# Taking the word table's normalization behind its first layer, with three smaller moves in the message rounds

### Which function is being tuned?

```python
V, C, D, N_ROUNDS, WIN = (64, 8, 128, 3, 4)
def _ln(x, g, b):
    mu = jnp.mean(x, axis=-1, keepdims=True)
    var = jnp.mean((x - mu) ** 2, axis=-1, keepdims=True)
    return (x - mu) * jax.lax.rsqrt(var + EPS) * g + b
...
h = emb[chunks] + pos[None, None, :, :]
local = h + _mlp2(_ln(h, lln_g, lln_b), lw1, lb1, lw2, lb2)
summ = local.mean(axis=2) @ pool_w + pool_b
...
hmsg = summ
for _ in range(N_ROUNDS):
    nbr = hmsg[:, idx]
    self_e = jnp.broadcast_to(hmsg[:, :, None, :], nbr.shape)
    msgs = _mlp2(jnp.concatenate([self_e, nbr], -1), msg_w1, msg_b1, msg_w2, msg_b2)
    agg = (msgs * valid[None, :, :, None]).sum(axis=2) / count[None, :, None]
    upd = _mlp2(jnp.concatenate([hmsg, agg], -1), upd_w1, upd_b1, upd_w2, upd_b2)
    hmsg = _ln(hmsg + upd, mln_g, mln_b)
bc = hmsg @ bc_w + bc_b
combined = (local + bc[:, :, None, :]).reshape(Bv, padded_T, D)[:, :Tv, :]
logits = _ln(combined, fln_g, fln_b) @ head_w
```

### Which lines change?

- The centring matrix `center` (identity minus 1/128) is made on DVE from the identity and no longer loaded with the constants. PE multiplies the words by it directly, right behind the transposes. DVE applies the gain only, and the first layer runs on centred, not yet scaled words.
- The row factors 1/sqrt(var) are spread over the partitions by two small matmuls for each half, copied to SBUF by DVE, and multiplied into the first layer's result by DVE; GELU reads that product. The norm's bias goes through the first layer by two one-column matmuls into `word_bias`.
- The seven filling matmuls between the transposes and the first layer are gone, and the residual rows of the words stand where PE's other inputs are not there yet.
- The bias of the state rows is added to the state on GpSimd (`h_ub`) in rounds 0 and 1, in place of one matmul by `ub_bc` in each of them and one in the constants.
- The first part of the centring of the attention weights (512 columns) moves from ahead of round 1 to ahead of round 2; the copies and splits behind it move with it, and splits of expert weights take their places.
- Repeated waits are taken out at one place (eleven of them become one, ahead of the first state) and put in at five others.

```diff
-            keep_warm(6, 6, 512, True)
-
+            pe.wait_ge(s("center_ready"), 1)
+            for g in range(2):
+                mm(PS[:, 4 * g, 0:256], center, htab[:, 2 * g:2 * g + 2, :].rearrange("p k n -> p (k n)")
+                   ).then_inc(s("centred_words"), 1)
             table_rows_of_words(0)
             table_rows_of_words(1)
-            keep_warm(6, 1, 512, True)
-
-            for k in range(4):
-                pe.wait_ge(s("xt_ready"), k + 1)
-                nc.tensor.transpose(PS[:, 4 * (k // 2), k % 2 * P:(k % 2 + 1) * P], xt[:, k, :], ident).then_inc(s("xtT"), 1)
-                if k >= 2:
-                    table_rows_of_words(k)
-
-            pe.wait_ge(s("ld_mlp"), 16)
-            for k in range(2):
+
+            def word_factors(g):
+
+                pe.wait_ge(s("rstd_t"), g + 1)
+                for k in range(2):
+                    i = mm(PS[:, factor_bank(g), k * P:(k + 1) * P],
+                           rstd["t"][:, 2 * g + k:2 * g + k + 1].broadcast_to([P, P]), ident)
+                i.then_inc(s("factor_mm"), 1)
+
+            def words_first_layer(k):
+
                 pe.wait_ge(s("lnT_ready"), k + 1)
                 for f in range(2):
                     mm(PS[:, mlp_bank(f, k), 0:256], tw[:, T_L1 + f * P:T_L1 + (f + 1) * P], lnT[:, k * 256:(k + 1) * 256]
                        ).then_inc(s("mlp1"), 1)
+
+            pe.wait_ge(s("ld_small"), 16)
+            pe.wait_ge(s("ld_mlp"), 16)
+            for f in range(2):
+                i = mm(PS[:, local_bank(0), 256 + f:257 + f], tw[:, T_L1 + f * P:T_L1 + (f + 1) * P], tb[:, B_LB:B_LB + 1],
+                       start=False)
+            i.then_inc(s("word_bias_mm"), 1)
+            word_factors(0)
+            words_first_layer(0)
+            word_factors(1)
+            words_first_layer(1)
             for k in range(2):
+                if k == 1:
+                    table_rows_of_words(2)
+                    table_rows_of_words(3)
...
-                mm(PS[:, B_ROW, 2:3], center, ub_bc[:, 0:1])
...
             for r in range(ROUNDS - 1):
-                mm(PS[:, B_ROW, 0:DT], ub_bc[:, :], center, stop=False)
                 if r == 1:
                     update_map_product()
-                    centre_attention_weights(0)
                     pe.wait_ge(s("h_ready"), 2)
                 else:
                     pe.wait_ge(s("bx_ready"), 1)
                 mm(PS[:, B_AGG, 0:NCHUNK], tw[:, T_UA:T_UA + P], hT[:, :], stop=False)
-                mm(PS[:, B_ROW, 0:DT], hT[:, :], center, start=False, stop=False)
+                pe.wait_ge(s("h_ub"), r + 1)
+                mm(PS[:, B_ROW, 0:DT], hT_ub, center, stop=False)
...
-            centre_attention_weights(1)
+            centre_attention_weights(0)
             pe.wait_ge(s("h_ready"), 3)
             mm(PS[:, B_AGG, 0:NCHUNK], tw[:, T_UA:T_UA + P], hT[:, :], stop=False)
+            centre_attention_weights(1)
             aggregate(2)
...
+            act.wait_ge(s("factor_ready"), 2)
             for k in range(2):
                 for f in range(2):
-                    act.wait_ge(s("mlp1"), 2 * k + f + 1)
-                    a(g1[:, f, k * 256:(k + 1) * 256], PS[:, mlp_bank(f, k), 0:256], ACT.Gelu,
-                      bias=tb[:, B_L1 + f:B_L1 + f + 1]).then_inc(s("g1_ready"), 1)
+                    act.wait_ge(s("scaled"), 2 * k + f + 1)
+                    a(g1[:, f, k * 256:(k + 1) * 256], g1[:, f, k * 256:(k + 1) * 256], ACT.Gelu,
+                      bias=word_bias[:, f:f + 1]).then_inc(s("g1_ready"), 1)
...
-            again("locb_ready", 2, 11)
+            act.wait_ge(s("locb_ready"), 2)
...
             lag_gelus(1)
-            act.wait_ge(s("wa_centred"), 1)
-            a(wa_hi[:, 0:W_CUT], centred(0), ACT.Copy, scale=SW).then_inc(s("wa_high"), 1)
             w1_high(0)
+            w1_high(1)
             update_gelu(1)
...
             lag_gelus(2)
+            act.wait_ge(s("wa_centred"), 1)
+            a(wa_hi[:, 0:W_CUT], centred(0), ACT.Copy, scale=SW).then_inc(s("wa_high"), 1)
             act.wait_ge(s("wa_centred"), 2)
             a(wa_hi[:, W_CUT:W_P], centred(W_CUT), ACT.Copy, scale=SW)
             a(wa_hi[:, W_R:W_END], wa[:, W_R:W_END], ACT.Copy, scale=SW).then_inc(s("wa_high"), 1)
-            w1_high(3)
+            update_gelu(2)
             w1_high(4)
-            update_gelu(2)
-            w1_high(5)
             state_square(2, state_row_bank(0), 0)
             state_square(3, state_row_bank(1), 1)
+            w1_high(5)
...
+            v.tensor_scalar(center, ident, -1.0 / DT, None, ALU.add).then_inc(s("center_ready"), 1)
+
+            def words_gain(k):
+                dve.wait_ge(s("centred_words"), k + 1)
+                v.tensor_scalar(lnT[:, k * 256:(k + 1) * 256], PS[:, 4 * k, 0:256], tb[:, B_LG:B_LG + 1], None, ALU.mult
+                                ).then_inc(s("lnT_ready"), 1)
+
+            def factors_copy(g):
+                dve.wait_ge(s("factor_mm"), g + 1)
+                v.tensor_copy(factors[:, 256 * g:256 * g + 256], PS[:, factor_bank(g), 0:256]).then_inc(s("factor_ready"), 1)
+
+            def words_scaled(k, f):
+                dve.wait_ge(s("factor_ready"), 2 * k + 1)
+                dve.wait_ge(s("mlp1"), 2 * k + f + 1)
+                cols = slice(k * 256, (k + 1) * 256)
+                tt(g1[:, f, cols], PS[:, mlp_bank(f, k), 0:256], factors[:, cols], ALU.mult).then_inc(s("scaled"), 1)
+
...
-            for k in range(4):
-                dve.wait_ge(s("rstd_t"), k // 2 + 1)
-                v.tensor_scalar(xt[:, k, :], word_row(k), mv["t"][:, k, 0:1], rstd["t"][:, k:k + 1],
-                                ALU.subtract, ALU.mult).then_inc(s("xt_ready"), 1)
...
-            for k in range(2):
-                dve.wait_ge(s("xtT"), 2 * k + 2)
-                v.tensor_scalar(lnT[:, k * 256:(k + 1) * 256], PS[:, 4 * k, 0:256], tb[:, B_LG:B_LG + 1],
-                                tb[:, B_LB:B_LB + 1], ALU.mult, ALU.add).then_inc(s("lnT_ready"), 1)
+            words_gain(0)
+            words_gain(1)
+            factors_copy(0)
+            dve.wait_ge(s("word_bias_mm"), 1)
+            tt(word_bias[:, :], PS[:, local_bank(0), 256:258], tb[:, B_L1:B_L1 + 2], ALU.add).then_inc(s("factor_ready"), 1)
+            words_scaled(0, 0)
+            words_scaled(0, 1)
+            factors_copy(1)
+            words_scaled(1, 0)
+            words_scaled(1, 1)
...
             w1_low(0)
-            dve.wait_ge(s("wa_high"), 1)
-            v.scalar_tensor_tensor(wa_lo[:, 0:W_CUT], centred(0), SW, wa_hi[:, 0:W_CUT], ALU.mult, ALU.subtract)
+            w1_low(1)
             transposed_state(1)
-            w1_low(1)
+            w1_low(2)
...
             for r in range(ROUNDS):
+                if r < ROUNDS - 1:
+                    pool.wait_ge(s("ub_ready"), 1)
+                    pool.wait_ge(s("h_ready"), r + 1)
+                    g.tensor_scalar(hT_ub, hT[:, :], ub_col[:, :], None, ALU.add).then_inc(s("h_ub"), 1)
                 power("u", r + 1, slice(0, 1))
```

More of the change, by code:

```diff
@@ L65 @@
 R_EMB, R_POS, R_ID, R_END = 0, 64, 72, 200
-C_CEN, C_CAUS, C_II, C_BLK, C_LEAST, C_FEW, C_PICK, C_END = (
-    0, 128, 256, 320, 384, 448, 452, 484)
+C_CAUS, C_II, C_BLK, C_LEAST, C_FEW, C_PICK, C_END = (
+    0, 128, 192, 256, 320, 324, 356)
 W_Q, W_K, W_V, W_KC, W_QC, W_P, W_R, W_END = 0, 256, 512, 576, 640, 704, 768, 776
@@ L119, in build @@
         ident = words_sb[:, R_ID:R_ID + P]
-        center = cst[:, C_CEN:C_CEN + P]
+        center = sb("center", [P, P])[:, :]
         tb = sm[:, S_TB:S_TB + B_END]
@@ L153, in build @@
         xt = sb("xt", [P, 4, DT])
+        word_bias = sb("word_bias", [P, 2])
         lnT = sb("lnT", [P, 4 * P])
@@ L159, in build @@
         top_p = sb("top_p", [P, POS, DT], F16)
+        factors = top_p[:, :, :].rearrange("p c n -> p (c n)").bitcast(F32)
         table_p = sb("table_p", [P, POS, DT], F16)
@@ L168, in build @@
         w2u = sb("w2u", [P, DT])
-        ub_bc = sb("ub_bc", [P, P])
+        ub_col = sb("ub_col", [P, 1])
         u2c = sb("u2c", [P, DT])
@@ L176, in build @@
         pre = sb("pre", [P, LAGS, NCHUNK])
-        state_consts = sb("state_consts", [P, 4])
-        updb1_all, msgb1_all, centred_ub, pool_b = (state_consts[:, k:k + 1] for k in range(4))
+        state_consts = sb("state_consts", [P, 3])
+        updb1_all, msgb1_all, pool_b = (state_consts[:, k:k + 1] for k in range(3))
         self_raw, nbr_raw, xg, hT_ub = (htab[:, k, :] for k in range(4))
@@ L259, in weights_loaded @@
         def weights_loaded(h, pr):
-            return (s("m_loaded1"), pr + 1) if h == 1 else (s(f"m_loaded0{pr}"), 1)
+            if h == 0:
+                return (s("m_copied"), 1) if pr == 2 else (s("m_loaded0"), (1, 2, 0, 3)[pr])
+            return s("m_loaded1"), pr + 1
         def few_before(r, d):
@@ L298, in local_bank, with factor_bank @@
             return (3, 5)[k]
+        def factor_bank(g):
+            return 6 + g
```

(34 more changed lines are left out.)

### What did one profiled run look like?

The page is one execution under the profiler, slowest core; times in us unless marked ns, Lnnn a source line. Parts: engine busy times, 40 slices in busy tenths (PEclk is TensorE's granted clock), DMA queues, the critical chain, the costliest instruction groups (busy, mean ns, idle before and its releaser), DMA issues.

```text
span 106.4 us, 3094 instructions; the slowest of 8 cores (106.3 to 106.4 us)
## 1 busy us (share of the span) xinstructions
PE 98.1 (92%) x930; PEld 58.6 (55%) x930; DVE 76.2 (72%) x255; ACT 67.2 (63%) x165; POOL 33.1 (31%) x44
## 2 busy tenths in 40 slices
PE   2999999999987997998999989999999999999980
PEld 1448798978865843445765543654444343355440
DVE  1279446938969979899998879975796884325851
ACT  4294894757859767794167877606668566758600
POOL 6542520020030252555618004520500021714540
PEclk9999999999999999999999999999999999999999
DMA  1898499910000000000000000000000000000011
GB/s 40 134 254 290 117 254 218 236 50 0 0 0 0 6 0 3 0 9 0 0 6 3 0 3 0 6 0 6 0 0 0 0 0 6 6 0 6 0 49 49
DMA packets 1760, 4.67 MB, mean 44 GB/s; under 512 B 208, under 2 KB 976, under 8 KB 1616
## 3 DMA queue, kind: packets, MB, share of 16 engines
q1 hardware_dynamic: 1744, 4.47, 16.6%
HBM read 4.21 MB, written 0.26 MB: 42 GB/s over the span
## 4 chain that ended last, share of the span: by engine, by line
PE 78%; issue 6%; DVE 6%; POOL 3%; ACT 3%; POOLq 1%; DVEq 0%; ACTq 0%
PE PS L409 74%; POOL rstd_u L1673 2%; DVE probs L1456 1%; PE PS L765 1%; POOLq L109 1%; POOL yacc L1731 1%; DVE g L1326 1%; ACT square L932 1%; PE PS L432 1%; DVE h_res L1394 1%; DVE ytmp L1568 1%; ACT gring L932 1%; ACT pre L932 1%; PE PS L441 1%; DVE idle L1203 0%
## 5 line engine op out<-in xcount | busy, mean ns | idle before, releaser
L932 ACT ACTIVATE gring<-PS,late 128x512 f32<-128x512 f32 x36 | 23.1, 684 | 9.9 <-PE PS L409 9.9
L409 PE MATMUL PS<-gring,late 128*64 128x512 f32 x72 | 18.7, 598 | 0.0
L409 PE MATMUL PS<-idle 128*128 128x512 f16 (+1 forms) x47 | 13.3, 416 | 1.9 <-DVE idle L1203 1.9
L409 PE MATMUL PS<-xs,w_hi 128*64 128x512 f16 x72 | 14.3, 384 | 0.3 <-ACT gring L932 0.2
L409 PE MATMUL PS<-xs,w_lo 128*64 128x512 f16 x72 | 14.1, 379 | 0.0
L1673 POOL TENSOR_TENSOR rstd_u<-ve_u,minus_half 128x1 f32<-128x1 f32 x4 | 3.0, 757 | 20.9 <-ACT square L932 20.9
L409 PEld LDWEIGHTS PS<-xs,w_hi 128*64 128x64 f16 x72 | 4.6, 108 | 8.6 <-issue 7.3
L409 PEld LDWEIGHTS PS<-idle 128*128 128x128 f16 x47 | 4.9, 111 | 6.5 <-issue 4.5
L1549 DVE COPY mb<-PS 128x512 f32<-128x512 f32 x7 | 4.7, 685 | 5.1 <-PE PS L409 5.1
L1721 POOL TENSOR_TENSOR probs<-probs,decays 128x512 f32<-128x512 f32 x4 | 5.2, 1294 | 9.5 <-ACT probs L932 9.5
L1456 DVE TENSOR_TENSOR probs<-PS,decays 128x512 f32<-128x512 f32 x12 | 7.7, 678 | 0.5 <-PE PS L409 0.5
(11 more groups left out here) (236 smaller groups left out, 233.9 us busy)
## 6 DMA issues: line engine op xcount, KB each, us to landing
w_raw<-in_w SPq DMA_DIRECT2D x2, 576.0 KB, 8.2
late<-in_w SPq DMA_DIRECT2D x1, 619.5 KB, 11.6
tw<-in_towerw SPq DMA_DIRECT2D x1, 608.0 KB, 6.6
ids_sb<-in_ids SPq DMA_DIRECT2D x1, 512.0 KB, 7.6
wa<-in_attnw SPq DMA_DIRECT2D x1, 470.0 KB, 4.9
tw<-in_towerw SPq DMA_DIRECT2D x1, 256.0 KB, 4.8
cst<-in_consts SPq DMA_DIRECT2D x1, 242.0 KB, 6.8
sm<-in_small SPq DMA_DIRECT2D x1, 148.0 KB, 3.3
```

What stands on the lines that cost most here:

```text
L409: return nc.tensor.matmul(o, lhsT, rhs, start=start, stop=stop, skip_group_check=True)
L932: return nc.scalar.activation(o, i, f, **kw)
```

### What were the times without the change?

| | us |
|---|---|
| median of 3 timed runs | 108.05 (107.99 to 108.16) |
| the profiled execution | 107.98, span 106.4 |
| PE busy | 98.1 (92% of the span) |
| VectorE busy | 76.2 (72%) |
| ScalarE busy | 67.2 (63%) |
| GpSimd busy | 33.1 (31%) |

### What happened to the run time?

The kernel needs nearly the same time, 0.23% less.

| | before | after |
|---|---|---|
| median, us | 108.08 (15 runs) | 107.89 (15 runs) |
| lowest to highest, us | 107.96 to 108.21 | 107.50 to 108.00 |
| ratio | | 0.9977, 95% interval 0.9969 to 0.9985 |
| the profiled execution | 107.98, span 106.4 | 107.89, span 106.4 |
| spans of the eight cores | 106.3 to 106.4 | 105.7 to 106.4 |

The account below looks back on a forecast made before the run. Chained steps up to the first state and in the message rounds, then a nearly always busy PE, were taken as the bound; 0.5 + 0.25 + 0.2 + 0.1 = 1.05 us, from 108.05 to 107.0 us, range 106.3 to 107.7.

Parts of the forecast that it names:

- the word stage: Start to second table copy: first layer near 8.9 instead of 9.70, copy near 12.95 instead of 13.49, gain 0.5 us.
- rounds 0 and 1: Message rounds: the matmul by ub_bc costs PE about 0.2 us in round 0; removed centring gives 0.1 in round 1.
- The clock: Word stage: centring matmuls start at 5.66 where the filling ones did, still slow, about 1.7 us.
- The way to a slower kernel that the prediction named: Without filling matmuls PE stays at slow clock through the first layer and beyond, about 109.5 us; chance of slower 0.08.
- The step that failed in the word stage: Behind the first layer: PE has nothing before the second layer, second table copy follows the first without gap, near 12.95.
- The six VectorE operations: First layer's results wait for two factor copies and four products, 0.42 us each; last GELU ends near 12.2.
- The repeated waits: Ahead of the first state: ScalarE spends 0.33 us on repeated waits; taking them out should give 0.25.
- Round 2: Round 2 takes the moved work in ScalarE's and VectorE's slack: zero.

### Why was the prediction wrong?

**The main cause.** The time fell by 0.19 us, not 1.05, because the two parts from which most was to come gave nothing. Measured at the second half's mask transposes, near 92.6 us, 0.96 us of the forecast is missing: 0.47 in the word stage, where 0.5 was forecast and 0.03 came, and 0.53 in rounds 0 and 1, where 0.3 was forecast and 0.23 was lost. The rest nearly cancels.

In the word stage the slowest core starts the first layer 0.84 us earlier (8.86 us for 9.70), and the way from there to the second table copy is 0.81 us longer (4.60 us for 3.79). That length did not depend on when the clock rose: it was 4.60 to 4.62 us on all eight cores. What the clock decides is where it begins. On the core whose PE clock rose earliest in that execution the first layer starts at 8.19 and the copy at 12.80, 0.7 us ahead of before, and its span is 105.7 us; but the kernel is as long as its slowest core, with 106.4. With one of two centring matmuls left out, a late core started the first layer at 8.49 and the kernel took 107.57 us. With the new word stage alone in the kernel before, the slowest core copied the table at 13.47 us, for 13.49, and the kernel took 108.30, no faster than before, though it also lost 0.26 us ahead of the first state (4.25 us for 3.99) and 0.35 ahead of the second half's token rows (2.91 for 2.56), where engines paused without waiting for anything.

**The clock, half right.** The prediction put the centring at slow clock and the first layer near 8.9 us, and the slowest core did just that. It had put the four centring passes at 1.7 us, and they took 1.91. What it had not seen is that this is a spread. After the first matmuls PE's clock rises from its lower level, 1.2 GHz, to 2.4, and on the eight cores of one execution it does so at different moments: the four centring passes took from 1.03 to 1.92 us. Before the change this was hidden. PE only multiplied the zero tile there, six times in 1.46 us on one core and 2.36 on another, and the first layer still started at 9.58 to 9.70 on all of them, because VectorE's normalization ended no earlier. Only on the core with 2.36 us did PE's own row of work reach that start, and there it cost some 0.04 us (9.70 for 9.65 to 9.67). The change put real work in place of the filling, and with it the spread on the path. The Trainium skill, "TensorE: Matmul & The Clock Gate", section "Part 1: The HAM clock gate", says that the activity monitor does not start anew with the kernel, so that the moment of the rise differs between runs. The page says it of runs; the trace shows such a spread between the cores of one execution (1.03 to 1.92 us). The way to a slower kernel that the prediction named, a slow clock through both layers, did not come: each half of either layer took 1.03 us on the slowest core, the full clock. It was also priced too low: doubling 1.97 us and as much again adds 3.9 us, and 109.5 is 1.5 us above the kernel before and 2.5 above the forecast.

**The step that failed in the word stage.** The prediction said that behind the first layer PE would have nothing in front of the second, so that the second table copy would follow the first without a gap: 4.05 us behind the first layer's start, from 8.9 to 12.95. It took 4.60 us, from 8.86 to 13.46. The first GELU began at 10.24, not near 10.1, and the last one ended at 12.46, not near 12.2; it ends 3.60 us behind the first layer's start, for 2.54 before. Behind that GELU the copy comes after 1.00 us, 1.25 before, where the forecast had 0.75. On PE the factor matmuls of the second half stand between the two halves of the first layer and push the start of the second from 0.86 us behind the first, the length of the first half's own passes, to 1.30 (8.86 to 10.16). But VectorE comes later still. It copies the second half's factors at 10.44, behind the first half's two products, multiplies at 11.03, and the third GELU, at 11.55, has waited 0.40 us for that. PE's residual rows between the halves of the second layer are not the cause: with them left out the stretch was still 4.55 us, and the chain of waits ran through VectorE's product, copy and product and then the GELU. The six VectorE operations were in the prediction, at 0.42 us each, which is what they took (0.42 for a copy, 0.76 for two products); what it had too short is the order in which they follow one another and the way behind the last GELU. No run took one of them away, so how the 0.55 us divides between them is read from the rows and not tested.

**The repeated waits: right, and a little more.** Eleven fulfilled waits of ScalarE became one; 0.25 us was forecast for it, and the way from table copy to first state fell by 0.34 (3.99 to 3.65 us). But that gain did not get through the rounds whole.

**The rounds: wrong in sign.** The prediction took 0.3 us out of rounds 0 and 1; from first state to the update GELU of round 1 they became 0.23 longer (10.75 us for 10.52). In round 0 PE now waits for the add on GpSimd, 1.10 us long, and begins the message matmuls 2.87 us behind the state, for 2.70. With the bias back on PE they began at 2.70 again, but the stretch up to the round's update GELU was 4.21 us, 4.23 with the add on GpSimd and 4.06 before. In that run VectorE was late in its place: the state came earlier, but the constants that VectorE reads did not (4.06 us behind the second table copy, 4.08 before). So nearly half of what the waits gave was lost in round 0 with the add on either engine. In round 1 the removed centring freed PE for nothing; with it back in place the stretch from state to update GELU was the same, 3.08 us. PE waited 0.46 us for GpSimd, and without GpSimd's part it waited for VectorE's messages; state to GELU took 3.05, 3.08 and 3.05 us in the kernel before, the changed one and the one with the bias on PE.

**Round 2: not free.** The prediction put the moved centring at zero. It cost 0.14 us: VectorE's last split ends 2.38 us behind the round's update GELU, for 2.24 before, and GpSimd's power, on which the token rows wait, ends only 0.42 us behind that split. Where VectorE leaves it alone (at 23.02) the power takes 0.57 us; here it took 1.15, and 1.02 before. With the centring back in round 1 the stretch from the GELU to the first token row was 2.84 us again, for 2.98, and the kernel took 107.66 us. The Trainium skill, "SBUF — State Buffer", section "SBUF: two separate sides", says that VectorE and GpSimd share a pair of ports, that VectorE takes it with two inputs from SBUF against a GpSimd operation that reads SBUF, and that one of them then holds it for a whole instruction. The traces agree in that a power started beside such splits ended 0.43 us behind the last of them in round 1 (0.88 us long) and 0.42 in round 2.

**What the prediction did not look for.** In these traces an engine here and there pauses 0.3 to 0.4 us without waiting for anything. In the changed kernel such a pause of VectorE stands in front of the experts' input on all eight cores (0.40 us at 58.72 on the slowest), and it cost 0.22 us between the first attention projection and the first expert matmul (17.10 for 16.88). One repeated wait more on VectorE, where it is idle, took it away, and the kernel took 107.67 us. Another pause, of ScalarE near 89.6 us, went away with the change: its activation there waited 0.74 us before and waits 0.46 now, probably the cause of the 0.27 us that the stretch from the first expert matmul to 92.6 gained, as the gain appears behind that place (PE is 0.17 us later than before at 89.94 and 0.09 earlier at 92.62). No run tested that.

**The sum.** On the slowest core: first layer 0.84 earlier, its stage 0.81 longer, waits 0.34 shorter, rounds 0 and 1 0.23 longer, round 2 and the token rows 0.10 longer, the pause 0.22, and 0.27 regained behind it: 0.09 us, by which the profiled execution is shorter (107.89 for 107.98). The other 0.10 of the medians' 0.19 is that the profiled execution of before was a short one for that kernel (107.98, median 108.08), and that of the changed kernel was not (107.89, its median). The changed kernel's times spread over 0.5 us, those of before over 0.25. That fits a clock that rises at different moments, but one execution of each was traced, so it is not shown.

**What stays open.** Whether all the repairs add up was not tried; the bias back on PE, the centring back in round 1 and the one wait each gave 0.2 to 0.25 us alone. What makes an engine pause at a given instruction is not shown by these runs, only that one such pause went away when one instruction was put in ahead of it.

### What carries over to other kernels?

Filling matmuls that seem idle can hide a clock that rises on each core at its own moment. Who replaces them with work on the path should price that work at the slow clock on the last core, because the slowest of eight cores is what counts, and should look at the spans of all cores before and after. When steps are added on an engine that works in program order, follow that engine's own row of work and not only the one that feeds it. When work comes earlier, ask for every input of its consumer whether it comes earlier too. And in a kernel at this level compare the same stretch in both traces before believing a difference of 0.2 us: a pause that has moved with the instruction count can be as large as the gain.

### What was unexpected in the hardware?

- The clock of PE rose on some cores ahead of the centring and on others only behind it: four passes over 256 columns took 1.03 us on one core and 1.92 us on another of the same kernel, and the whole span followed, 105.7 or 106.3 us.
- A repeated, already fulfilled wait costs ScalarE about 0.055 us (four of them from 17.16 to 17.38 us, in the kernel with the new word stage alone), and one more of them on an idle VectorE made the kernel 0.2 us faster.
- GpSimd needed 1.10 us for an add over 128 x 128 values in round 0 and 0.75 in round 1, with VectorE at work in both stretches.
- The landing of the first layer's weights held PE up on 13 of the 48 cores that the six experiments traced, by 0.18 to 0.75 us: the word stage is now close to its load.
